# Attention and mixture kernel: last accumulator in column halves, tokens' scales spread by DMA, one addition moved on GpSimd

### Which function is being tuned?

```python
def _gn(v, G=32, eps=1e-05):
    B_, C_, H_, W_ = v.shape
    g = v.reshape(B_, G, C_ // G, H_, W_)
    m = jnp.mean(g, axis=(2, 3, 4), keepdims=True)
    s = jnp.var(g, axis=(2, 3, 4), keepdims=True)
    return ((g - m) / jnp.sqrt(s + eps)).reshape(v.shape)

def _L0_conv_ref(x, w_qkv, w_proj, b_proj):      # 8 heads of 12
    ...
    attn = jax.nn.softmax(jnp.einsum('bhnd,bhmd->bhnm', q, k) * SCALE, axis=-1)
    out = jnp.einsum('bhnm,bhmd->bhnd', attn, v)
    ...
    out = jnp.einsum('bnc,oc->bno', out, w_proj) + b_proj
    return out.transpose(0, 2, 1).reshape(b, c, h, w)

def _L1_conv_ref(x, gate_w, gate_b, w1, b1, w2, b2):   # E, HID, K = 4, 96, 2
    x_flat = x.transpose(0, 2, 3, 1).reshape(-1, c)
    scores = jax.nn.softmax(x_flat @ gate_w + gate_b, -1)
    top_v, top_i = jax.lax.top_k(scores, K)
    top_w = jax.nn.softmax(top_v, -1)
    wmap = top_w.T.reshape(K, b, h, w)
    present = (top_i[:, :, None] == jnp.arange(e)[None, None, :]).any(0)
    coef = jnp.einsum('ke,kbhw->ebhw', present.astype(x.dtype), wmap)
    hdn = jax.nn.relu(jnp.einsum('bchw,edc->ebdhw', x, w1) + b1[:, None, :, None, None])
    y = jnp.einsum('ebdhw,eod->ebohw', hdn, w2) + b2[:, None, :, None, None]
    return jnp.einsum('ebohw,ebhw->bohw', y, coef)

x = x + _L0_conv_ref(_gn(x), ...)
x = x + _L1_conv_ref(_gn(x), ...)
```

### Which lines change?

1. The last accumulator is copied, its denominators formed, inverted and spread, and the result projected and added in two column halves of 256, each with a PSUM bank of its own and semaphores of its own. The statistics of the last image's second group norm are taken in pieces of 256, four in all, which are gathered into 72 columns where there were 36.
2. The order of PE between these steps is another: one piece of `mix` after the denominators, two before the mean, three after it. The idle matmuls there are gone.
3. A token's scales are stored from their 8x128 form to memory and loaded twice, each time repeated over 96 partitions, through SP's queue, where matmuls and ACT copies spread them. The stores of the first image come behind both images' loads in that queue.
4. The second image's transpose of scales stands before its last hidden piece on PE, and the copy of it before the last relu on ACT. Its spreads stood between the pieces of `mix`; the count stands after the first three pieces now.
5. GpSimd adds the first image's residual once the second image's scales are there.

```diff
-TAIL = ((None, 1, 0, 0), (SLOTS, 1, 0, 1), (SLOTS + 0.5, 1, 0, 0), (SLOTS + 1, 0, 2, 1), (SLOTS + 2, 3, 0, 1),
-        (SLOTS + 4, 0, 0, 0))
+CHUNKS = 2
+CHUNK = HALF // CHUNKS
+CHUNK_QT = QT // CHUNKS
+CHUNK_BANKS = (SC, SC + 1)
+LAST = OWN * HALVES - 1
...
-    put(SLOTS, "den")
-    put(SLOTS + 0.5, "inverse den")
-    put(SLOTS + 1, "proj", OWN * HALVES - 1)
     put(SLOTS + 2, "mean", OWN + 1)
     put(SLOTS + 4, "gate", 1)
     if mixing:
         put(SLOTS + 5, "turn", 1)
-        for half in range(HALVES):
-            put(SLOTS + 6 + half, "spread", 1, half)
     put(COUNT, "count")
     ordered = [job for slot in sorted(at) for job in at[slot]]
     return at, {job: n for n, job in enumerate(ordered)}
...
+        scale_dram = nc.dram_tensor("scale_scratch", (OWN, N), F32).ap()
...
+        chunk_mm = [sem(f"chunk_mm{c}") for c in range(CHUNKS)]
+        chunk_out = [sem(f"chunk_out{c}") for c in range(CHUNKS)]
+        scale_out = [fixed(f"scale_out{b}") for b in range(OWN)]
+        scale_in = [[fixed(f"scale_in{b}{i}") for i in range(HALVES)] for b in range(OWN)]
...
-                   (b2_sb, b2), (spread_sb, spread_den), (one_row_sb, one_row))
+                   (b2_sb, b2), (spread_sb, spread_den))
...
+            def spread_scale(b):
+
+                _, number = misc_jobs(True)
+                sp.wait_ge(misc_out, number["turn", b] + 1)
+                sp.dma_start(scale_dram[b].rearrange("(t p) -> t p", p=P), scale_t[:, b]).then_inc(scale_out[b], 16)
+                sp.wait_ge(scale_out[b], 16)
+                for half in range(HALVES):
+                    cols = slice(half * HALF, (half + 1) * HALF)
+                    sp.dma_start(scale_c[:, b, cols], scale_dram[b:b + 1, cols].broadcast_to([C, HALF])).then_inc(
+                        scale_in[b][half], 16)
+
...
+            for b in range(OWN):
+                spread_scale(b)
             for i in range(HALVES):
                 store(0, i, slice(i * HALF, (i + 1) * HALF), stored)
...
-                    pe.matmul(ps[0:C, MISC, 0:GRP * HALVES * 6], same[:],
-                              placed[:, r].rearrange("c t k -> c (t k)"), start=True, stop=True).then_inc(misc_ready, 1)
+                    src = placed[:, r] if r < LAST else last_placed[:]
+                    pe.matmul(ps[0:C, MISC, 0:GRP * src.shape[2]], same[:],
+                              src.rearrange("c t k -> c (t k)"), start=True, stop=True).then_inc(misc_ready, 1)
...
-                def den_():
-
-                    pe.wait_ge(acc_out, OWN * HALVES)
-                    turn("den")
-                    for q in range(QT):
-                        mm = pe.matmul(ps[:, MISC, q * NH:(q + 1) * NH], acc_sb[1][:, q * P:(q + 1) * P],
+                def den_(c):
+
+                    pe.wait_ge(acc_out, LAST + 1 + c)
+                    for q in range(CHUNK_QT * c, CHUNK_QT * (c + 1)):
+                        mm = pe.matmul(ps[:, CHUNK_BANKS[c], q * NH:(q + 1) * NH], acc_sb[1][:, q * P:(q + 1) * P],
                                        spread_sb[:, 0:P:LW], start=True, stop=True)
-                    mm.then_inc(misc_ready, 1)
-
-                def inverse_den():
-
-                    pe.wait_ge(den_ready, 1)
-                    turn("inverse den")
-                    for q in range(QT):
-                        mm = pe.matmul(ps[:, MISC, q * P:(q + 1) * P], den_rows[:, q * P:(q + 1) * P], identity[:],
+                    mm.then_inc(chunk_mm[c], 1)
+
+                def inverse_den(c):
+
+                    pe.wait_ge(chunk_out[c], 1)
+                    for q in range(CHUNK_QT * c, CHUNK_QT * (c + 1)):
+                        mm = pe.matmul(ps[:, CHUNK_BANKS[c], q * P:(q + 1) * P], den_rows[:, q * P:(q + 1) * P], identity[:],
                                        start=True, stop=True)
-                    mm.then_inc(misc_ready, 1)
+                    mm.then_inc(chunk_mm[c], 1)
+
+                def last_proj(c):
+
+                    pe.wait_ge(chunk_out[c], 2)
+                    cols = slice(c * CHUNK, (c + 1) * CHUNK)
+                    pe.matmul(ps[0:C, CHUNK_BANKS[c], cols], wp_sb[:], on[1][:, cols],
+                              start=True, stop=True).then_inc(chunk_mm[c], 1)
...
-                def spread_to(b, half, bank):
-
-                    for q in range(QT):
-                        mm = pe.matmul(ps[0:C, bank, q * P:(q + 1) * P], one_row_sb[:, half * QT + q], scale_t[:, b],
-                                       start=True, stop=True)
-                    return mm
-
-                def spread_first(half):
-
-                    if half == 0:
-                        pe.wait_ge(misc_out, number["turn", 0] + 1)
-                    spread_to(0, half, SC + half).then_inc(first_spread, 1)
-
-                def spread(b, half):
-                    turn("spread", b, half)
-                    spread_to(b, half, MISC).then_inc(misc_ready, 1)
...
-                done, spreads = 0, 0
-                for slot, more, halves, idle in TAIL:
-                    do_jobs(slot)
+                def mix_first(pieces):
+
                     if mixing:
-                        for n in range(done, done + more):
+                        for n in pieces:
                             mix(n)
-                        for half in range(spreads, spreads + halves):
-                            spread_first(half)
-                    done += more
-                    spreads += halves
-                    keep_warm(idle, SC + 2)
+
+                for c in range(CHUNKS):
+                    den_(c)
+                mix_first((0,))
+                for c in range(CHUNKS):
+                    inverse_den(c)
+                for c in range(CHUNKS):
+                    last_proj(c)
+                mix_first((1, 2))
+                do_jobs(SLOTS + 2)
+                mix_first((3, 4, 5))
+                do_jobs(SLOTS + 4)
                 if mixing:

                     for i in range(BLK * HALVES):
                         half, blk = divmod(i, BLK)
-                        if i < HALVES:
-                            pe.wait_ge(first_spread_out, i + 1)
+                        if i < CHUNKS:
+                            pe.wait_ge(chunk_out[i], 3)
+                        if i == BLK * HALVES - 1:
+                            do_jobs(SLOTS + 5)
                         wait(pe, hid_out, i - ROT + 1)
                         pe.matmul(ps[:, SC + i % ROT, :], w1_sb[:, blk * P:(blk + 1) * P],
                                   xn[:, 1, half * HALF:(half + 1) * HALF], start=True, stop=True).then_inc(hid_ready, 1)
-                    do_jobs(SLOTS + 5)
-                    for blk, slot in enumerate((SLOTS + 6, COUNT, SLOTS + 7)):
+                    for blk in range(BLK):
                         mix(BLK * HALVES + blk)
-                        do_jobs(slot)
+                    do_jobs(COUNT)

...
-                    nc.scalar.copy(acc_sb[hh % HALVES][:], ps[:, ACC, :]).then_inc(acc_out, 1)
+                    for cols in (slice(0, HALF),) if hh < LAST else [slice(c * CHUNK, (c + 1) * CHUNK) for c in range(CHUNKS)]:
+                        nc.scalar.copy(acc_sb[hh % HALVES][:, cols], ps[:, ACC, cols]).then_inc(acc_out, 1)
...
-                if mixing:
-                    for half in range(HALVES):
-                        act.wait_ge(first_spread, half + 1)
-                        nc.scalar.copy(scale_c[:, 0, half * HALF:(half + 1) * HALF],
-                                       ps[0:C, SC + half, :]).then_inc(first_spread_out, 1)
                 deviation(3)
                 gate_exp(1)
                 if mixing:
@@ -1099,9 +1100,9 @@
                     for i in range(BLK * HALVES):
                         if i == BLK:
                             weight_exp(1)
+                        if i == BLK * HALVES - 1:
+                            do_jobs(SLOTS + 5)
                         relu(i)
-                    for slot in range(SLOTS + 5, SLOTS + 8):
-                        do_jobs(slot)
                 else:
...
-                    nc.vector.bn_aggr(mv[:, r], ps[0:C, MISC, 0:GRP * HALVES * 6]).then_inc(misc_out, 1)
+                    width = GRP * 6 * (HALVES if r < LAST else HALVES * CHUNKS)
+                    nc.vector.bn_aggr(mv[:, r], ps[0:C, MISC, 0:width]).then_inc(misc_out, 1)
...
+                    if OWN + b < LAST:
+                        link(item_stats(OWN + b, half))
+                        if half == HALVES - 1:
+                            gather(OWN + b)
+                    else:
+                        for c in range(CHUNKS):
+                            chunk_stats(half, c)
+
+                def chunk_stats(half, c):
+                    start = half * HALF + c * CHUNK
+                    link(nc.vector.bn_stats(last_stats[:, half * CHUNKS + c, :], X[:, OWN - 1, start:start + CHUNK]))
+
+                def last_den(c):
+
+                    dve.wait_ge(chunk_mm[c], 1)
```

(72 more changed lines are left out.)

### Where does the old version spend its time?

How to read it: one execution, slowest core, us unless ns; L and a number is a source line. 1 busy time by engine, 2 the same in 40 slices (tenths; PEclk the granted TensorE clock), 3 DMA queues, 4 the chain that set the end, 5 groups by cost and what they waited for, 6 DMA issues and landing times.

```text
span 265.5 us, 3794 instructions; the slowest of 8 cores (263.7 to 265.5 us)
## 1 busy us (share of the span) xinstructions
PE 249.5 (94%) x1308; PEld 87.3 (33%) x1308; DVE 192.2 (72%) x407; ACT 166.5 (63%) x334; POOL 50.6 (19%) x66
## 2 busy tenths in 40 slices
PE   5899289999999999999999999999999999999992
PEld 1344123332334323332232233223224232256451
DVE  3749275989877888879898887989895352637752
ACT  2598124777677786767678776776778767702520
POOL 6180059606700200400020040002003100001100
PEclk9999858999999999999999999999999999999798
DMA  6343653401481261100000010000001000000102
GB/s 158 74 64 76 177 144 95 133 2 57 132 207 54 69 180 27 44 1 2 0 2 5 2 41 0 2 0 3 6 0 43 4 0 0 0 2 0 59 5 68
DMA packets 8795, 12.88 MB, mean 48 GB/s; under 512 B 3696, under 2 KB 5712, under 8 KB 8408
## 3 DMA queue, kind: packets, MB, share of 16 engines
q1 hardware_dynamic: 8336, 12.43, 17.9%
q10 hardware_dynamic: 432, 0.12, 0.3%
HBM read 8.72 MB, written 3.00 MB: 44 GB/s over the span
## 4 chain that ended last, share of the span: by engine, by line
PE 84%; SPq 5%; DMA 4%; DVE 2%; issue 2%; ACT 1%; ACTq 0%; DVEq 0%
PE ps L821 24%; PE ps L779 23%; PE ps L797 19%; PE ps L735 4%; PE ps L885 3%; SPq L386 2%; DMA Ks<-k_first_scratch 2%; PE ps L701 2%; PE ps L654 2%; DMA place<-in_ident 2%; PE ps L712 2%; PE ps L668 1%; SPq L404 1%; PE ps L694 1%; PE ps L642 1%
## 5 line engine op out<-in xcount | busy, mean ns | idle before, releaser
L1348 DVE TENSOR_REDUCE hm<-ps 128x1 f32<-128x512 f32 x224 | 139.6, 683 | 28.7 <-PE ps L797 28.5
L1065 ACT ACTIVATE probs<-ps 128x512 f32<-128x512 f32 x256 | 132.7, 600 | 40.2 <-PE ps L779 40.1
L779 PE MATMUL ps<-Qs,Ks 111*128 111x512 bf16 x256 | 93.8, 381 | 0.4 <-ACT probs L1065 0.4
L797 PE MATMUL ps<-Ks,Qs 108*128 108x512 bf16 x224 | 86.4, 389 | 6.1 <-issue 5.8
L821 PE MATMUL ps<-probs,V 128*32 128x512 f32 x512 | 68.2, 605 | 0.0
L779 PEld LDWEIGHTS ps<-Qs,Ks 111*128 111x128 bf16 x256 | 24.4, 98 | 67.6 <-ACT probs L1065 44.8
L1465 POOL TENSOR_TENSOR mparts<-mts,ones 16x128 bf16<-16x128 f32 x16 | 6.2, 390 | 147.8 <-ACT mts L974 147.1
L797 PEld LDWEIGHTS ps<-Ks,Qs 108*128 108x128 bf16 x224 | 21.9, 98 | 36.0 <-DVE hm L1348 15.9
L821 PEld LDWEIGHTS ps<-probs,V 128*32 128x32 f32 x512 | 10.1, 108 | 24.2 <-ACT probs L1065 22.9
L1198 DVE CUSTOM_DVE_ANT_0 probs<-ps,probs 128x512 f32<-128x512 f32 x16 | 10.2, 688 | 3.8 <-ACT probs L1020 2.3
L1233 DVE TENSOR_SCALAR parts_all<-ps,b_sb 128x512 f32<-128x512 f32 x6 | 4.5, 751 | 9.8 <-PE ps L701 9.8
(11 more groups left out here) (127 smaller groups left out, 182.9 us busy)
## 6 DMA issues: line engine op xcount, KB each, us to landing
Qs<-q_scratch SPq DMA_DIRECT2D x18, 144.0 KB
Ks<-k_scratch SPq DMA_DIRECT2D x6, 288.0 KB
Ks<-k_first_scratch SPq DMA_DIRECT2D x4, 288.0 KB
Qs<-q_first_scratch SPq DMA_DIRECT2D x6, 144.0 KB
q_scratch<-parts_all SPq DMA_DIRECT2D x3, 288.0 KB, 8.1
X<-in_x SPq DMA_DIRECT2D x4, 192.0 KB, 4.1
den<-r_scratch SPq DMA_DIRECT2D x3, 256.0 KB
Ks<-parts_all SPq DMA_DIRECT2D x8, 72.0 KB
```

The lines of the kernel that those rows point to most:

```text
L779: mm = pe.matmul(ps[:, bank, n * queries:(n + 1) * queries], Ks[0:ROWS, b, g, j, kt * P:(kt + 1) * P], Qs[0:ROWS, b, half, g, j, tile * P: ...
L797: pe.matmul(ps[:, MXB + m % ROT, :], Qs[0:PAIRS, b, half, g, h, qt * P:(qt + 1) * P], Ks[0:PAIRS, b, g, h, kh * HALF:(kh + 1) * HALF], sta ...
L1065: nc.scalar.activation(probs[:, a % 2, j, :], ps[:, SCORE_BANKS[HG * a + j], :], ACT.Exp, scale=SCALE).then_inc(exp_done, 1)
L1348: nc.vector.tensor_reduce(hm[u % 2][:, h, qt, kh:kh + 1], ps[:, MXB + n % ROT, :], AX.X, ALU.max).then_inc(max_done, 1)
```

### What were the times without the change?

| what | value |
|---|---|
| time, median of three | 269.7 us (267.22, 269.70, 269.96) |
| the profiled execution | 267.31 us |
| its span on the slowest core (core 5) | 265.5 us |
| spans of the eight cores | 263.7 to 265.5 us |
| granted TensorE clock, mean over a core's span | 0.969 to 0.974 |
| busy shares, core 5 | PE 94%, DVE 72%, ACT 63%, POOL 19% |
| end of the last product with V, core 5 | 232.5 us |
| end of the last hidden piece, core 5 | 252.2 us |
| end of the last vector instruction, core 5 | 261.3 us |

### What did the forecast say?

The prediction took TensorE's chain of waits behind the last attention step as the bound: 1.4 us at the front plus 1.6 at the end is 3.0, less about 0.2 for frictions, 2.8 us; 266.9 us, range 264.6 to 269.2.

### What happened to the run time?

About level: a run takes 0.44% more time than it did.

The changed kernel took 269.92 us in the median (268.18 to 271.54, 20 runs) where the kernel before took 268.49 us (267.22 to 271.10, 20 runs). The ratio is 1.0044, with a 95% interval of 1.0023 to 1.0066: slower by 0.4%, some 1.2 us, where 2.8 us of gain were forecast.

A forecast was written before the change was run, and what follows sets the result against it.

The forecast's parts named there:

- 1.4 us for the front of the tail: Denominators to mean matmul: first image's spread and two idle matmuls go, one product piece moves in; mean and gate 1.4 us earlier.
- 1.6 us for its end: Second image's end: two spreads, 2.1 us, leave TensorE for a store, a wait and two loads; 1.6 us counted as gain.
- GpSimd's later addition: First image's residual addition in the tail: frees a vector instruction of the gate, disturbs the flags, off the chain; no size given.
- a drop of the clock: Tail without idle matmuls: clock drops on every core, costing the hidden layer 1.5 us or more; with slow loads 270.9 us.
- halving the columns adds little: Front of the tail: halves hide little; denominators start some 0.2 us sooner, paid back in fixed costs of small instructions.
- The last stores follow the last addition: Kernel's end: last addition moves from 261.3 to about 258.3 us, and the forecast time takes this as gain.
- 2 to 3 us for the scales' repeated load: Second image's end: with this load time, scales are there close to when the vector engine has finished the count.
- loads of 4.1 us or more: Second image's end: it waits for the repeated loads, half that gain goes; with the clock drop 270.9 us.

### Why was the prediction wrong?

The prediction was 266.9 us, 2.8 us faster than a median of three runs, 269.7 us; measured was a loss of 1.2 us on the 268.49 us that the kernel before took in 20 runs. Its sum had two terms, 1.4 us for the front of the tail and 1.6 us for its end, and it put two things aside: GpSimd's later addition, as off the chain, and a drop of the clock, as the way to a slower time.

**The main cause of the outcome is the late addition on GpSimd.** It lay over three small vector instructions of the choice of experts, which took 2.60 us instead of 0.59, and the flag (which says that each expert is present, and which SyncE's branch to the last stores waits for) came 1.6 to 2.0 us late. With that one wait of GpSimd taken out of the changed kernel the flag came 2.05 us earlier on average, the cores ended 1.74 us earlier (30.74 us after the last accumulator's copy instead of 32.48; 1.5 to 1.7 us between cores at the same clock in the hidden layer), and the kernel took 268.66 us, level with the kernel before (ratio 1.0008, 0.9971 to 1.0045; the interval alone would not tell it from the changed kernel's 1.0044). The same wait added to the kernel before made that 2.3% slower, with the flag 1.76 us later.

**The second cause is the clock in the hidden layer.** Without the three idle matmuls six of eight cores ran part of it at 1.2 GHz (on core 5, granted 0.57 over four microseconds), before the change one of eight. The first five pieces took 6.24 us there and 4.54 at full clock. With the idle matmuls back all eight cores stayed at 1.00 in that layer and the cores ended 1.04 us earlier on average (ratio of the times 1.0013, 0.9981 to 1.0044). The two causes are tied: with the late addition still there, TensorE waited 1.76 us for the count, and behind that wait five of these eight cores ran the last shares of the product at the half clock, 4.50 us instead of 2.81. With both causes taken away the kernel was faster than the one before, ratio 0.9966 (0.9935 to 0.9996), and the cores ended 1.56 us earlier than before the change: the two together make 2.5 of the 4 us between forecast and result.

Step by step:

1. *The spread and the idle matmuls leave the front, the mean comes 1.4 us earlier.* Right, and a little small. The mean's matmul starts 6.06 us after the copy on core 5, and started 7.85 us after it: 1.79 us. The gate keeps 1.67 and the hidden layer 1.58. That halving the columns adds little fits this: spread (1.91) and two idle matmuls (0.54), less the piece of product moved in (0.93), make 1.52.

2. *GpSimd's later addition frees one instruction of the gate and disturbs the flags, which is not on the chain.* This is the step that failed. Its first half is so: the gate's subtraction fell from 1.11 to 0.19 us. That was worth 0.4 us: on cores at full clock the hidden layer ended 16.60 us after the copy, and 17.03 with the addition put back early. But the flags were on the chain. Before the change the choice of experts was ready 20.83 us after the copy on the seven cores at full clock, and the first weight load of the count that needs it started at 20.89; only core 5, at the half clock in its hidden layer, had 0.85 us between the two. In the changed kernel the choice was ready at 20.89 us even on the two cores at full clock, where the front had gained 1.58 us, and at 22.3 to 22.6 on the other six, and TensorE stood 1.6 to 1.8 us for it. The Trainium skill, SBUF — State Buffer, section "SBUF: two separate sides", tells of a port pair that the vector engine and GpSimd share as a lock held for a whole instruction, taken by vector instructions with two SBUF inputs where GpSimd's instruction reads SBUF. The trace agrees: the two of the three that were stretched each have two inputs in SBUF, and they last 1.18 and 1.20 us, about as long as one of GpSimd's two additions (2.49 us both).

3. *The last stores follow the last addition.* Taken for granted, and wrong. Behind the flag SyncE loads it and branches, and only then comes to the second image's stores: the first is issued 4.0 us after the flag on core 5, and 3.6 us after it before. Before the change the vector engine finished so late that this was hidden for the last store (flag at 256.47 us, last addition at 261.31). Two cores of the changed kernel kept the full clock in the hidden layer; on one of them, core 6, the last addition ended 1.7 us earlier than before the change (25.52 us after the copy instead of 27.21), yet the core ended at 31.56 us, later than the 31.1 to 31.5 of the seven full-clock cores before the change: the stores were waiting for the branch. With nothing but these stores moved ahead of the branch in the changed kernel, cores with the same clock ended 0.8 us earlier.

4. *At the end 1.6 of the 2.1 us of the spreads are gained.* Not so in the changed kernel: on that core 6 the last addition is 1.69 us earlier, and 1.58 of this is the front's, so 0.1 us is from the end. In the vector engine's program the finishing steps stand behind the count and the flag, and on every core of the changed kernel the first of the second image's three additions ended 1.4 us after the flag. Taking work from TensorE shortens nothing there once TensorE waits for the count. So this term failed through step 2, and its size was about right: with the addition early and the idle matmuls back, the last addition ended 2.8 and 2.7 us earlier than before the change on the two cores whose vector engine didn't wait for the scales (24.41 and 24.49 us after the copy), and 1.24 us of this is the hidden layer's earlier start, which leaves about 1.5 from the end.

5. *2 to 3 us for the scales' repeated load.* Sized too small: on core 5 the loads landed 4.2 us after issue in the median, on the other seven cores 3.0 to 3.7. In the changed kernel this cost nothing, since the flag was later. With the addition early, the vector engine waited for them 0.47 to 1.69 us on seven of eight cores. So the loads were not the cause of the loss; they are the limit that comes next. With the addition early and the idle matmuls back they still cost 0.4 us in the mean of the cores, and 0.9 us more was lost between the last addition and the core's end (5.03 us against 4.13 before the change); together that is about what separates that kernel's gain of 1.56 us from the 2.8 forecast.

6. *The strongest way to slower: loads of 4.1 us or more and a clock drop on every core, worth 1.5 us or more.* The drop came, on most cores and with that size (6.24 against 4.54 us). It was given too little weight, though one of eight cores already showed it before the change. The Trainium skill, TensorE: Matmul & The Clock Gate, Part 1, says that the clock starts out halved and that activity lifts it, which fits what the idle matmuls did here. They are no guarantee: in the run with the addition early and the idle matmuls back one core of eight was at the half clock in the hidden layer. Over all traces it was 2 of 40 cores with idle matmuls and 19 of 24 without.

What stays open: why two cores of the changed kernel kept the full clock without idle matmuls, as all eight had the same instructions; how much of the 0.2 us by which the timed loss exceeds the traces' 0.95 lies in the part ahead of the last accumulator's copy, which differs by 2.5 us between the cores of the changed kernel's trace; and what the column halves and the scales by DMA are worth each, as neither was run without the other.

### What carries over to other kernels?

Before a GpSimd instruction is moved, ask which vector instructions it will come to lie over, and how much slack their results have: three small ones with two SBUF inputs took four times as long together here. An instruction stream that branches on a computed flag put 3.4 to 4.5 us between the flag and what was issued behind the branch, so the flag's path is a second critical path beside the results', and a gain on one counts only as far as the other allows. And work that looks idle may hold the clock: compare the granted clock by stage on every core, before and after, and count from an event that the change can't touch, since here the slowest core's page put 1.9 us of chance ahead of the change.

### What did the runs show of the hardware?

- A wait of TensorE of 1.6 us for the count, in the kernel before with the late addition alone, was followed by a granted clock of 0.62 over four microseconds, and the last twelve matmuls took 5.44 us instead of 2.83. One added wait on GpSimd, 1.8 us at the flag, cost 2.3% of the kernel.
- In the four traces where TensorE waited 1.6 to 1.8 us for the count, 18 cores had kept the full clock in the hidden layer just before, and 14 of these ran the last twelve matmuls in 4.2 to 5.4 us. The other 14 cores had been at the half clock in the hidden layer, and all of them ran these matmuls in 2.81 us.
- From the flag to the first DMA issue behind SyncE's load and branch there were 3.6 us in the kernel before and 4.0 us in the changed one, on core 5; over all cores of the six kernels that have the stores behind the branch it was 3.4 to 4.5 us.
- A load of 192 KB that repeats 2 KB over 96 partitions took 3.0 to 4.2 us from issue to landing (the medians of the eight cores of the changed kernel), where an image half of the same size took 4.0 to 4.4 us in the same trace.
- The time from the start to the last accumulator's copy varied from 231.6 to 236.7 us between cores and runs, with the same work ahead of it but for one small weight load and, in the changed kernel and its variants, the transfers of the first image's scales.
